# DVE's instructions on two SBUF inputs in a fused attention and FP4 MLP tail moved to PSUM operands, POOL and ACT

## The chip, the cores and the metric

The kernel runs on one core of one Trainium2 chip. The metric is the device time of an execution in microseconds (us), as the median of several runs. The core's engines are PE (TensorE, matmuls and transposes), DVE (VectorE), ACT (ScalarE), POOL (GpSimd) and SP (SyncE, which issues DMAs here). Each works through its own list of instructions in order; they wait for one another on semaphores.

## What is computed

Two transformer layers on 16 sequences of 512 tokens, width 128, each with attention and an MLP, and a layer norm after each of the four. The change touches the last three norms and the second layer, which the kernel computes in one phase, the tail:

```python
x = _layernorm(x + L0_attn(x))
x = _layernorm(x + L0_ffn(x))      # 8 experts, top 2; the tail adds the two experts' rows: N1
x = _layernorm(x + L1_attn(x))     # 16 heads of 64, rotary, distance bias: N2
x = _layernorm(x + L1_ffn(x))      # FP4 rounding of x, of h and of the weights: N3
def fp4_quant_dequant(x):          # blocks of 16
    scale = jnp.maximum(jnp.max(jnp.abs(xb), axis=-1, keepdims=True) / 6.0, 1e-12)
    xn = xb / scale
    return _GRID[jnp.searchsorted(_MID, jnp.abs(xn))] * jnp.sign(xn) * scale
gate, y = fp4_linear(x, w_gate), fp4_linear(x, w_up)     # 128 -> 352
return fp4_linear(jax.nn.silu(gate) * y, w_down)         # 352 -> 128
```

## The kernel before

Four phases run one after the other: loading and splitting x, attention 0, a norm, the experts (to about 1,090 us), then the setup of the tail's weights and, from 1,138 us on, `tail_phase` (L1170). The change lies in `tail_phase` alone.

**Batches, units, quarters.** A batch b is one sequence: 512 tokens in QT = 4 tiles of 128; there are 16. Attention 1 handles two heads at a time, a unit g, 8 units a batch. A unit has four quarters p, one for each tile of queries; t = 4g + p counts a batch's quarters from 0 to 31. Each engine's `step` is written out for every (b, g), two batches longer than there are batches, so that side work of earlier batches can follow. There is no planner: which piece stands in which quarter is written by hand in each engine's `slot_start`, `slot_end` or `unit_middle`, and each engine keeps that order.

**A quarter of attention.** PE computes the scores of the next quarter (L1340, two heads, float16 high and low parts in three passes), transposes the exponentials of this one (L1350), projects q and k of unit g+2 (p 0, 1), the output of unit g-2 (p 2) or v (p 3), and multiplies P by V for unit g-1 (L1362). DVE adds the bias to the scores and takes their maximum in one custom instruction a head (L1596), copies half of the transposed P (L1606), and in some quarters normalizes attention (L1628, before the reduction in p 0), adds the output to x (L1637, p 2) and inverts the denominators. ACT takes the exponentials (L1492) and copies the other half of P (L1501), q and k (L1475) and v (L1481). PE's next scores wait for the first exp of the quarter before, its transposes for both.

**Rotary, on three engines.** SP swaps halves of q and k by DMA, four DMAs each (L1854). POOL makes three tensor_tensor instructions of each of q and k for unit g+2 (`rope`, L1910 to L1913). For unit g+1, DVE casts to float16 (`rope_hi`, L1612, in quarters p 0 and 1) and POOL subtracts (`split_lo`, L1919). POOL's step is: split_lo of q, `unit_middle`, split_lo of k, rope. The scores of unit g+1 begin in PE's fourth quarter and wait for both split_lo. SP's queue also carries the rows of reciprocal denominators (L1861, L1870), the stores and the loads of x.

**Side work.** While attention 1 of batch b runs, three other batches pass through:
- b+1: POOL gathers the experts' rows (`gather`, L1929, eight indirect DMAs a batch in units 1, 3, 5, 6, two batches ahead, into a double buffer `got`); DVE adds them to x in eight scalar_tensor_tensor instructions on two SBUF tensors (`add_expert`, L1650, quarters 1 and 9). Norm N1 follows, and PE transposes x (L1406).
- b-1: norm N2, FP4 rounding of x (`largest_x`, `scale_x` L1698, `mag_x` on ACT, `round_x`, `scaled_x` on POOL L1940), transposes (L1395), then for each tile the gate's matmul (L1417), tanh and a copy on ACT (L1526, L1527), `gate_linear` on DVE (L1715, two SBUF tensors), the up matmul (L1423), `multiply` (L1722); at the end the block maxima and scales of h.
- b-2: FP4 rounding of h (POOL L1945, ACT L1535, DVE L1744 and L1748 in halves of two tiles, POOL L1951), transposes (L1375), the down matmuls (L1382), `add_y` (L1754), norm N3, store.

A norm is `count` and `variance` on DVE (L1655, L1660, L1662), one power on POOL (L1936), four small instructions on DVE (`newton`, L1669 to L1675), and four activations on ACT (L1508). All side matmuls and transposes share one PSUM bank, `side`; the other seven serve attention. At the start, gathers, add_expert, N1 and rotary of batch 0 stand ahead of the loop; in its last two rounds only side work is left.

## Time and profile before

| what | us |
|---|---|
| median of 3 runs (3477.12 to 3478.4) | 3477.81 |
| the profiled execution | 3476.0 |
| its span, first to last instruction | 3474.3 |
| PE busy | 2778.3 (80%) |
| DVE busy | 2562.4 (74%) |
| ACT busy | 1836.9 (53%) |
| POOL busy | 1910.9 (55%) |

Engine shares are of the span; an instruction that has been issued and cannot go on counts as busy, so a long DVE row may be work or waiting. The durations below come from the profiled execution, whose own time is 1.7 us above its span and 1.8 us below the runs' median. Times of single rows count from the start of its span. Quarters of batch 8 start around 2278.6 us.

### The profile page before, as it was taken

To read this page: it belongs to the slowest core of one execution; us is meant where nothing else is said; L and a number is where in the kernel's file an instruction comes from. 1 tells how busy PE (TensorE), PEld (TensorE's weight loads), DVE (VectorE), ACT (ScalarE), POOL (GpSimd) and SP (SyncE) were. 2 spreads that over 40 slices of the span, in tenths; PEclk is the share of its full clock that TensorE was granted. 3 is DMA by queue.
4 is the path that set the end of the run, shared out by engine and by line. 5 is a ranking of instruction groups with operands and counts; after the bars stand their busy time and mean duration, and the time that the engine had idled before them with its cause. 6 is when DMAs were issued, how large, how long until landed. Compare 5 with 4: busy or idle time off the path is not lost. (4 is left out here: it accounts for less than half of the span.)

```text
span 3474.3 us, 63837 instructions
## 1 busy us (share of the span) xinstructions
PE 2778.3 (80%) x19037; PEld 1522.2 (44%) x19038; DVE 2562.4 (74%) x5878; ACT 1836.9 (53%) x4278; POOL 1910.9 (55%) x1568
## 2 busy tenths in 40 slices
PE   2999740069992498998999989999899899998994
PEld 1333230058881244444444544444444444454452
DVE  5899972023335478889888898888888988888873
ACT  1444330046664466665665656656566566665661
POOL 0011204744441677767677667766676767766651
PEclk8999855589996699999999999999999999999995
DMA  3000042111111121211212212121121121221110
GB/s 110 1 0 0 1 147 116 52 50 57 57 57 38 47 64 51 62 47 51 56 51 56 57 50 58 50 56 55 45 64 47 52 56 52 56 57 47 53 44 9
DMA packets 163890, 180.59 MB, mean 52 GB/s; under 512 B 38128, under 2 KB 101552, under 8 KB 162352
## 3 DMA queue, kind: packets, MB, share of 16 engines
q1 hardware_dynamic: 135856, 151.22, 15.1%
q0 software_dynamic: 8192, 16.79, 1.7%
q10 hardware_dynamic: 19584, 9.44, 0.9%
q8 instruction: 124, 2.03, 0.2%
q14 instruction: 134, 1.10, 0.1%
HBM read 74.04 MB, written 36.18 MB: 32 GB/s over the span
## 5 line engine op out<-in xcount | busy, mean ns | idle before, releaser
L1596 DVE CUSTOM_DVE_ANT_0 a_score<-a_score,a_bias 128x512 f32<-128x512 f32 x1024 | 688.3, 713 | 240.0 <-PE a_score L1340 237.7
L1492 ACT ACTIVATE a_prob<-a_score,a_neg_max 128x512 f32<-128x512 f32 x1024 | 693.1, 686 | 289.2 <-DVE a_neg_max L1596 288.9
L1919 POOL TENSOR_TENSOR a_qk_lo<-a_qk,a_qk_hi 128x512 f16<-128x512 f32 x256 | 317.0, 1238 | 602.9 <-DVE a_qk_hi L1612 601.9
L1350 PE MATMUL a_turned<-ident,a_prob 128*128 128x128 f32 x4096 | 582.5, 287 | 0.0
L1362 PE MATMUL a_mixed<-a_pT,a_v 128*64 128x512 f32 x2048 | 555.9, 621 | 6.9 <-DVE a_attT L1628 6.9
L1350 PEld LDWEIGHTS a_turned<-ident,a_prob 128*128 128x128 f32 x4096 | 458.3, 145 | 226.8 <-issue 168.3
L1501 ACT ACTIVATE a_pT<-a_turned 128x512 f32<-128x512 f32 x512 | 305.7, 597 | 473.0 <-PE a_turned L1350 473.0
L1606 DVE COPY a_pT<-a_turned 128x512 f32<-128x512 f32 x512 | 350.9, 685 | 5.6 <-PE a_turned L1350 5.6
L1913 POOL TENSOR_TENSOR a_qk<-a_qk,a_qk_sw 128x512 f32<-128x512 f32 x256 | 332.0, 1297 | 20.1
L1910 POOL TENSOR_TENSOR a_qk<-a_qk,a_cc 128x512 f32<-128x512 f32 x256 | 328.1, 1282 | 11.3 <-DMA a_qk_sw<-a_qk 9.7
L1911 POOL TENSOR_TENSOR a_qk_sw<-a_qk_sw,a_ss 128x512 f32<-128x512 f32 x256 | 328.1, 1282 | 0.0
L1340 PE MATMUL a_score<-a_qk_hi 64*128 64x512 f16 x1024 | 204.0, 394 | 154.4 <-ACT a_prob L1492 145.2
L967 DVE TENSOR_TENSOR moe_rT_lo<-moe_rT_ps,moe_rT_hi 128x256 f16<-128x256 f32 x72 | 30.6, 425 | 323.4 <-ACT moe_rT_hi L926 323.4
L863 POOL TENSOR_TENSOR moe_h_lo<-moe_h,moe_h_hi 128x512 f16<-128x512 f32 x144 | 163.5, 1156 | 180.3 <-ACT moe_h_hi L939 180.3
L1340 PEld LDWEIGHTS a_score<-a_qk_hi 64*128 64x128 f16 x1024 | 50.5, 93 | 442.6 <-issue 230.5
L489 POOL TENSOR_TENSOR a_piece<-a_piece 128x512 f32<-128x512 f32 x16 | 24.7, 1545 | 379.5 <-ACT a_piece L401 379.5
L1492 ACT ACTIVATION_READ_ACCUMULATOR a_prob<-a_score,a_neg_max 128x1 f32 x1024 | 209.6, 205 | 0.0
L1340 PE MATMUL a_score<-a_qk_lo,a_qk_hi 64*128 64x512 f16 x1024 | 201.2, 388 | 0.0
L1340 PE MATMUL a_score<-a_qk_hi,a_qk_lo 64*128 64x512 f16 x1024 | 200.8, 387 | 0.0
L874 PE MATMUL moe_rT_ps<-ident,moe_in 128*128 128x128 f32 x144 | 30.1, 291 | 209.3 <-DMA moe_in<-moe_rows 189.5
L809 POOL DMA_INDIRECT moe_rows<-x_tok,moe_dest x128 | 122.8, 959 | 103.3 <-issue 103.3
L1362 PEld LDWEIGHTS a_mixed<-a_pT,a_v 128*64 128x64 f32 x2048 | 103.4, 136 | 146.4 <-issue 61.3
(300 smaller groups left out, 6426.9 us busy)
## 6 DMA issues: line engine op xcount, KB each, us to landing
a_qk_sw<-a_qk SPq DMA_DIRECT2D x1024, 64.0 KB, 2.0
a_rden_bc<-a_rden_rows SPq DMA_DIRECT2D x256, 128.0 KB, 2.9
moe_rows<-moe_zero SPq DMA_DIRECT2D x9, 1024.0 KB, 11.9
moe_in<-moe_rows SPq DMA_DIRECT2D x72, 128.0 KB, 2.1
moe_results<-moe_res ACTq DMA_DIRECT2D x72, 128.0 KB, 1.9
a_rden_rows<-a_rden_T SPq DMA_DIRECT2D x512, 1.0 KB
ld_stage<-in_xT_dram SPq DMA_DIRECT2D x16, 256.0 KB, 2.8
x_rows<-x_tok SPq DMA_DIRECT2D x16, 256.0 KB, 2.3
```

Of the source, the lines that this page charges most:

```text
L863: pool.tensor_tensor(h_lo[:, r, 2 * hf:2 * hf + 2, :], h32[:, hf, :].rearrange("p (c s) -> p c s", c=2), h_hi[:, r, 2 * hf:2 * hf + 2, :], ...
L1340: mm = pe.matmul(score[(2 * n + h) % 3][:, :], wq[rows, r, 0, q], xk[rows, r, 1, :], start=(a == 0), stop=(a == 2))
L1350: mm = pe.transpose(turned[h][:, c, :], prob[:, p % 2, h, c * P:(c + 1) * P], ident[:, :])
L1362: mm = pe.matmul(mixed[d, :], v32[:, c, d], pT[:, r, h, c, :], start=(c == 0), stop=(c == QT - 1))
L1492: act.activation(prob[:, p % 2, h, :], score[(2 * n + h) % 3][:, :], ACT.Exp, bias=neg_max[:, p, h:h + 1], scale=-1.0, accum_out=sums[:, g ...
L1501: act.activation(pT[:, g % 2, 0, :, p * P:(p + 1) * P], turned[0][:, :, :], ACT.Copy).then_inc(pT0_done, 1)
L1596: dve.tensor_tensor_reduce(out=bank[:, :], in0=bank[:, :], in1=bias[:, 2 * g + h, j:j + S], scale=-UNSCALE, scalar=BIG, op0=ALU.add, op1=A ...
L1606: dve.tensor_copy(pT[:, g % 2, 1, :, p * P:(p + 1) * P], turned[1][:, :, :]).then_inc(pT1_done, 1)
L1910: pool.tensor_tensor(a, a, cc[:, :], ALU.mult).then_inc(rope_step, 1)
L1911: pool.tensor_tensor(y, y, ss[:, :], ALU.mult).then_inc(rope_step, 1)
L1913: pool.tensor_tensor(a, a, y, ALU.add).then_inc(rope_step, 1)
L1919: pool.tensor_tensor(qk_lo[:, r, m, :], qk32[:, r, m, :], qk_hi[:, r, m, :], ALU.subtract).then_inc(rope_lo_done, 1)
```

## The change

All of it is in `tail_phase`.

- The casts `rope_hi` go from DVE to ACT, at the end of its quarters p 0 and 1, behind the exponentials.
- `add_expert` goes from DVE to POOL: for each of the two experts one multiplication of all four tiles by the broadcast gate, in place in `got`, and one addition, at the end of units 1 and 2. `got` has one buffer instead of two, and the gathers move to units 5, 6 (end) and 6, 7 (middle).
- The norms: DVE keeps `bn_stats` and `bn_aggr` (`moments`, all four tiles in one quarter). The epsilon, the power and the Newton steps are eight POOL instructions on 4 elements a partition, each waiting for the one before (`inverse_root`).
- FP4 of x: the scales are worked out in the `side` bank (quarter 14), the block product goes to POOL (`divided_x`, end of unit 3), ACT writes the magnitudes into `side` (quarter 19), and `round_x` reads them from there, both steps in quarter 19.
- FP4 of h: the same with `side`; magnitudes and rounding go tile by tile (quarters 3, 4, 5, 7), each magnitude waiting for the rounding before it, and `scaled_h` is in halves (units 1 and 3).
- `gate_linear` reads the gate from `side` instead of a copy; the copy on ACT goes, and `up_rows` waits for `gate_linear`. Gate and up stand one quarter later.
- turn_h, down and add_y stand one quarter earlier, turn_xq moves from quarter 19 to 22, N1 and N3 later.

```diff
@@ tensor
-                    pe.wait_ge(hq_done, b + 1)
...
+                pe.wait_ge(hq_done, 2 * b + i // 2 + 1)
...
+                if i == 2 and batch(b + 1):
+                    pe.wait_ge(x_step, X_STEPS * (b + 1) + X_SCALED)
...
-                pe.wait_ge(gate_read, 2 * (QT * b + i) + 2)
+                pe.wait_ge(swish_done, QT * b + i + 1)
...
-                if batch(b - 2) and t in (11, 13, 15, 17):
-                    turn_h(b - 2, (t - 11) // 2)
-                if batch(b - 2) and t in (12, 14, 16, 18):
-                    down(b - 2, (t - 12) // 2)
-                if batch(b - 1) and t == 19:
-                    turn_xq(b - 1)
+                if batch(b - 2) and t in (10, 12, 14, 16):
+                    turn_h(b - 2, (t - 10) // 2)
+                if batch(b - 2) and t in (11, 13, 15, 17):
+                    down(b - 2, (t - 11) // 2)
+                if batch(b - 1) and t == 22:
+                    turn_xq(b - 1)
...
@@ scalar
+            def rope_hi(b, g, m):
+                u = b * G + g
+                act.wait_ge(rope_step, 6 * u + 3 * m + 3)
+                wait(act, score_mm, T * (u - 1))
+                act.activation(qk_hi[:, g % 2, m, :], qk32[:, g % 2, m, :], ACT.Copy).then_inc(rope_hi_done, 1)
...
-                act.activation(linear[:, i % 2, :], side[:, 0:F], ACT.Copy).then_inc(gate_read, 1)
...
+                act.wait_ge(x_v_done, b + 1)
+                if batch(b - 1):
+                    act.wait_ge(y_added, QT * b)
...
+                act.activation(side[:, :], x_v[:, :], ACT.Abs, scale=GRID_STEP).then_inc(x_mag_done, 1)
...
+                if i == 0:
+                    act.wait_ge(h_mul, QT * (b + 1))
+                else:
+                    act.wait_ge(h_step, H_STEPS * b + H_SCALED + 2 * i)
+                act.activation(side[:, 0:F], h_v[:, i, :], ACT.Abs, scale=GRID_STEP).then_inc(h_mag_done, 1)
...
@@ vector
-                dve.scalar_tensor_tensor(block_view(x_v[:, :]), block_view(x[:, b % SLOTS_X, :, :]), -SHRINK,
-                                         over_block(x_inv[:, :]), ALU.mult, ALU.mult).then_inc(x_step, 1)
+                dve.reciprocal(other, one).then_inc(x_step, 1)
+                dve.tensor_copy(x_scale[:, :], one).then_inc(x_step, 1)
+                dve.wait_ge(x_step, X_STEPS * b + 3)
+                dve.tensor_scalar(x_inv[:, :], other, -SHRINK, None, ALU.mult).then_inc(x_step, 1)
...
+                dve.scalar_tensor_tensor(s, s, 1.0, side[:, 0:F], ALU.add, ALU.mult).then_inc(swish_done, 1)
...
+                v = h_v[:, i, :]
+                dve.scalar_tensor_tensor(v, side[:, 0:F], GRID_LEAST, v, ALU.max, ALU.add).then_inc(h_step, 1)
+                dve.wait_ge(h_step, H_STEPS * b + H_SCALED + 2 * i + 1)
+                dve.scalar_tensor_tensor(v, side[:, 0:F], GRID_LEAST, v, ALU.max, ALU.subtract).then_inc(h_step, 1)
...
@@ gpsimd
+                rows, part = x[:, b % SLOTS_X, :, :], got[:, :, k, :]
+                weight = gate[:, k, b * QT:(b + 1) * QT].unsqueeze(2).broadcast_to([P, QT, D])
+                pool.tensor_tensor(part, part, weight, ALU.mult).then_inc(moe_added, 1)
+                pool.wait_ge(moe_added, 4 * b + 2 * k + 1)
+                pool.tensor_tensor(rows, rows, part, ALU.add).then_inc(moe_added, 1)
...
+                pool.tensor_tensor(v, mv[m][:, :, 1], eps[:, :], ALU.add).then_inc(root_step[m], 1)
+                pool.tensor_scalar(o, mv[m][:, :, 0], -1.0, None, ALU.mult).then_inc(root_step[m], 1)
+                pool.wait_ge(root_step[m], ROOT_STEPS * b + 2)
+                pool.tensor_tensor(r, v, half[:, :], ALU.pow).then_inc(root_step[m], 1)
...
+                pool.wait_ge(root_step[m], ROOT_STEPS * b + 7)
+                pool.tensor_tensor(o, o, i, ALU.mult).then_inc(root_step[m], 1)
...
             def unit_middle(b, g):
+                if batch(b - 2):
+                    if g == 0:
+                        divided_h(b - 2)
+                    if g in (1, 3):
+                        scaled_h(b - 2, g // 2)
+                    if g == 5:
+                        inverse_root(N3, b - 2)
+                if batch(b - 1):
+                    if g == 2:
+                        inverse_root(N2, b - 1)
+                if g == 4 and batch(b + 1):
                     inverse_root(N1, b + 1)
+                if g in (6, 7) and batch(b + 2):
+                    gather(b + 2, g - 5)
+
+            def unit_end(b, g):
+                if g in (1, 2) and batch(b + 1):
+                    add_expert(b + 1, g - 1)
+                if g == 3 and batch(b - 1):
+                    divided_x(b - 1)
                 if g == 4 and batch(b - 1):
                     scaled_x(b - 1)
+                if g in (5, 6) and batch(b + 2):
+                    gather(b + 2, (0, 3)[g - 5])
```

## Rows read from the trace of the kernel before

**Rows 1.** The table of stretches: 13 batches, the pipeline, its last batch, the end.

```profile
core 0: us, PE busy (x) PEld busy (x) DVE busy (x) ACT busy (x) POOL busy (x), PEclk, DMA share, GB/s
1432.00:3263.00 1831.00, 1679.95 (x10971) 881.47 (x10968) 1578.55 (x3678) 1130.87 (x2755) 1271.25 (x1007) 0.97 0.19 53
1184.36:3388.93 2204.57, 2031.67 (x13342) 1063.83 (x13342) 1881.72 (x4415) 1371.42 (x3345) 1524.03 (x1210) 0.97 0.19 53
3263.00:3388.93 125.93, 123.07 (x829) 64.91 (x828) 105.47 (x259) 82.96 (x203) 75.55 (x57) 0.99 0.16 45
3388.93:3474.30 85.37, 40.81 (x128) 22.63 (x128) 32.19 (x83) 16.36 (x33) 14.97 (x8) 0.58 0.03 10
```

**Rows 2.** In order of time, PE in four quarters without a stall.

```profile
2303.14 0.39 PE L1340 MATMUL a_score<-a_qk_hi 64*128 64x512 f16 x2
...
2303.89 1.09 PE L1350 MATMUL a_turned<-ident,a_prob 128*128 128x128 f32 x8
...
2306.57 0.39 PE L1340 MATMUL a_score<-a_qk_hi 64*128 64x512 f16 x2
...
2317.15 0.39 PE L1340 MATMUL a_score<-a_qk_hi 64*128 64x512 f16 x2
```

**Rows 3.** In order of time, DVE and PE in quarter 2 of batch 8.

```profile
2287.92 4.06 DVE L1650 SCALAR_TENSOR_TENSOR tl_x<-tl_got,moe_gate,tl_x 128x128 f32<-128x128 f32 x4
...
2293.61 0.61 PE L1340 MATMUL a_score<-a_qk_hi 64*128 64x512 f16 x2 [3.16 <-ACT a_prob L1492]
...
2295.00 1.97 PE L1350 MATMUL a_turned<-ident,a_prob 128*128 128x128 f32 x8
```

**Rows 4.** Single lines: duration ns min/median/max.

```profile
L1698 DVE SCALAR_TENSOR_TENSOR m_x_v<-tl_x,m_x_inv x16: 692/4179/4507, 1359.3 to 3410.5; 128x512 f32<-128x512 f32 x16
...
L1936 POOL TENSOR_TENSOR tl_root<-tl_var,tl_half x48: 1006/1042/1628, 1155.0 to 3468.0; 128x4 f32<-128x4 f32 x48
```

**Rows 5.** In order of time, DVE and POOL in quarter 14 of batch 8.

```profile
2343.00 4.17 DVE L1698 SCALAR_TENSOR_TENSOR m_x_v<-tl_x,m_x_inv 128x512 f32<-128x512 f32 x1
...
2345.35 1.26 POOL L1911 TENSOR_TENSOR a_qk_sw<-a_qk_sw,a_ss 128x512 f32<-128x512 f32 x1
...
2346.70 1.60 POOL L1913 TENSOR_TENSOR a_qk<-a_qk,a_qk_sw 128x512 f32<-128x512 f32 x1
```

**Rows 6.** Groups in the 13 batches: xcount, busy us, mean ns, idle before.

```profile
L1913 POOL TENSOR_TENSOR a_qk<-a_qk,a_qk_sw 128x512 f32<-128x512 f32 x208 | 270.1, 1299 | 16.3
...
L1612 DVE CAST a_qk_hi<-a_qk 128x512 f16<-128x512 f32 x208 | 127.7, 614 | 0.0
...
L1650 DVE SCALAR_TENSOR_TENSOR tl_x<-tl_got,moe_gate,tl_x 128x128 f32<-128x128 f32 x104 | 105.4, 1071 | 0.0
...
L1698 DVE SCALAR_TENSOR_TENSOR m_x_v<-tl_x,m_x_inv 128x512 f32<-128x512 f32 x13 | 51.8, 3982 | 0.5
...
L1945 POOL TENSOR_TENSOR m_h_v<-m_h,m_h_inv 128x1408 f32<-128x1408 f32 x13 | 33.7, 2595 | 0.0
...
L1940 POOL TENSOR_TENSOR m_x_v<-m_x_v,m_x_scale 128x512 f32<-128x512 f32 x13 | 13.7, 1054 | 0.0
...
L1531 ACT ACTIVATE m_x_mag<-m_x_v 128x512 f32<-128x512 f32 x13 | 8.2, 628 | 0.0
```

**Rows 7.** The table of stretches, instructions on tl_root alone: DVE, POOL.

```profile
1432.00:3263.00 1831.00, 83.34 (x117) 47.84 (x39) 0.97 0.19 53
```

**Rows 8.** In order of time, DVE and ACT in the clean quarter from 2306.57.

```profile
2307.58 0.70 DVE L1596 CUSTOM_DVE_ANT_0 a_score<-a_score,a_bias 128x512 f32<-128x512 f32 x1 [0.35 <-PE a_score L1340]
...
2308.51 0.68 ACT L1492 ACTIVATE a_prob<-a_score,a_neg_max 128x512 f32<-128x512 f32 x1
...
2308.85 0.69 DVE L1606 COPY a_pT<-a_turned 128x512 f32<-128x512 f32 x1
```

**Rows 9.** In order of time, the start of the tail on DVE.

```profile
1151.06 2.31 DVE L1650 SCALAR_TENSOR_TENSOR tl_x<-tl_got,moe_gate,tl_x 128x128 f32<-128x128 f32 x8 [12.04 <-DMA tl_got<-moe_results,moe_dest]
```

More of the change, by code:

```diff
@@ L1388, in turn_xq @@
                 pe.wait_ge(xq_done, b + 1)
[L1389 to L1392 removed]
+                if batch(b + 2):
+                    pe.wait_ge(xT_lo_done, b + 3)
                 for i in range(QT):
@@ L1577, in step @@
                             exps(*after, 0)
+                    if p < 2 and exists(*after):
+                        rope_hi(*after, p)
                     slot_end(b, QT * g + p)
@@ L1584, in _ @@
                     copy_qk(0, g, m)
+            for m in range(2):
+                rope_hi(0, 0, m)
             exps(0, 0, 0)
@@ L1756, in slot_start @@
             def slot_start(b, t):
-                if batch(b - 2) and t in (13, 15, 17, 19):
-                    add_y(b - 2, (t - 13) // 2)
+                if batch(b - 2) and t in (12, 14, 16, 18):
+                    add_y(b - 2, (t - 12) // 2)
+                if batch(b - 1) and t == 14:
+                    scale_x(b - 1)
                 if batch(b - 1) and t in (24, 26, 28, 30):
-                    multiply(b - 1, (t - 24) // 2)
+                    gate_linear(b - 1, (t - 24) // 2)
+                if batch(b - 1) and t in (25, 27, 29, 31):
+                    multiply(b - 1, (t - 25) // 2)
             def slot_end(b, t):
                 if batch(b + 1):
-                    if t in (1, 9):
-                        add_expert(b + 1, t // 8)
-                    if t == 11:
-                        dve.wait_ge(moe_added, 2 * QT * (b + 2))
+                    if t == 15:
+                        dve.wait_ge(moe_added, 4 * (b + 2))
                         count(N1, b + 1, range(QT))
-                        variance(N1, b + 1)
-                    if t == 14:
-                        newton(N1, b + 1)
+                        moments(N1, b + 1)
                     if t == 21:
@@ L1821, in step @@
                         copy_p(b, g, p)
-                    if p < 2 and exists(*after):
-                        rope_hi(*after, p)
                     if p == 2:
@@ L1832, in _ @@
             dve.wait_ge(rden_zero, 1)
-            for k in range(2):
-                add_expert(0, k)
-            dve.wait_ge(moe_added, 2 * QT)
+            dve.wait_ge(moe_added, 4)
             count(N1, 0, range(QT))
-            variance(N1, 0)
-            newton(N1, 0)
+            moments(N1, 0)
             split_lo(0)
-            for m in range(2):
-                rope_hi(0, 0, m)
             maxima(0, 0, 0)
@@ L1933, in inverse_root, with add_expert @@
-            def inverse_root(m, b):
-                pool.wait_ge(var_done[m], b + 1)
-                wait(pool, fixed[m], 4 * b)
-                pool.tensor_tensor(root[m][:, :], var[m][:, :], half[:, :], ALU.pow).then_inc(root_done[m], 1)
+                                            ).then_inc(gathered, 16)
+            def add_expert(b, k):
+                if k == 0:
+                    pool.wait_ge(x_loaded[b % 2], 16 * (b // 2 + 1))
+                    pool.wait_ge(gathered, 32 * QT * (b + 1))
+                rows, part = x[:, b % SLOTS_X, :, :], got[:, :, k, :]
[3 more added lines that the diff above has]
+                pool.tensor_tensor(rows, rows, part, ALU.add).then_inc(moe_added, 1)
@@ L1981, in step @@
                         rope(*then, m)
-            pool.memset(half[:, :], -0.5).then_inc(half_set, 1)
-            pool.memset(hq[:, :, F:FP], 0.0).then_inc(pads, 1)
-            pool.wait_ge(half_set, 1)
+                unit_end(b, g)
+            pool.memset(half[:, :], -0.5).then_inc(constants, 1)
+            pool.memset(eps[:, :], LN_EPS).then_inc(constants, 1)
+            pool.memset(hq[:, :, F:FP], 0.0).then_inc(constants, 1)
+            pool.wait_ge(constants, 3)
             for i in range(QT):
                 gather(0, i)
+            for k in range(2):
+                add_expert(0, k)
             inverse_root(N1, 0)
```

297 lines of the change are left out of this document (125 added, 172 removed).

## The prediction, on record before the result

> **What bounds the kernel now.** I read the page's busy shares first: no engine is full over the span, so the average tells little. Then come a table of stretches, one batch in order of time, and groups of instructions. The stretches [rows 1] put 2,204.57 us, nearly two thirds of the time, into the pipeline of attention 1 and its side work, where PE is busy 2,031.67 us at a mean granted clock of 0.97. The 13 batches that carry all side work take 1,831.00 us, 140.8 us each, and PE stands still 151.05 us of that, 11.6 us a batch. The clock's missing 0.03 is 55 us more, 4.2 us a batch. So PE is the bound, with 15.8 us a batch of standing and half-speed work on top of about 125.
>
> How low PE can go is seen in four quarters without a stall [rows 2]: the score matmuls of the first start at 2303.14, those of the second at 2306.57, 3.43 us later, and those of the fifth at 2317.15. That is 14.0 us a unit, 112 a batch, which leaves 13 us of the 125 for the side matmuls.
>
> Where PE loses its time: DVE's four add_expert instructions take 4.06 us and hold up the next score reduction, and behind it exp on ACT; PE waits 3.16 us for that exp [rows 3]. After that gap the eight transposes take 1.97 us instead of 1.09 [rows 2, 3]: the clock has fallen from 2.4 to 1.2 GHz for some microseconds. The same happens with the second add_expert (quarter 9), and in a milder way in quarters 13 to 16 with scale_x and the Newton steps.
>
> Why those instructions are long is the heart of it. The eight add_expert instructions of the start, with POOL idle, take 2.31 us, 0.29 each [rows 9]; in the 13 batches one takes 1.07 [rows 6]. The block product of scale_x takes 692 ns at best and 4,179 in the median [rows 4]. All of these read two SBUF tensors. One product starts at 2343.00 and ends at 2347.17; POOL's instructions follow one another all the while, and it gets through only behind the first short pause that POOL makes, from 2346.61 to 2346.70 [rows 5]. The Trainium skill, "SBUF — State Buffer", section "Who interferes with whom", has it that a VectorE instruction with two SBUF inputs and a GpSimd instruction that reads SBUF exclude each other, the later one waiting for the first to finish. The row agrees on who blocks, but here one DVE instruction waits for more than one of POOL's. By the rule a block costs at most one POOL instruction, 1.3 us, and the product would take 2.0; by the row 4.17.
>
> **The change, part by part (per batch, from the 13 batches, [rows 6, 7]).** DVE loses add_expert, 105.4 / 13 = 8.1 us; the casts of rope_hi, 127.7 / 13 = 9.8; the block product, 51.8 / 13 = 4.0; the Newton steps that read the root, 83.34 / 13 = 6.4. That is 28.3 us of 121.4 (1578.55 / 13 [rows 1]), and the fourth Newton step and the variance additions come on top, some 2 us that I put at the same price. gate_linear, freed of its second SBUF operand, gets shorter, rounding h by quarters and the extra copies of the scales get longer, each by some tenths: together nothing. DVE comes to about 91 us.
>
> ACT gets 16 casts. The trace has no such cast from SBUF; the nearest row is the magnitude of x, 512 elements from SBUF in 628 ns, so 10.0 us. The four copies of the gate go, and the magnitudes of h come in four pieces instead of one: less than nothing together. From 87.0 (1130.87 / 13) to at most 97 us, under PE's 125.
>
> POOL gets add_expert as four instructions: two products at the broadcast price of 1,054 ns (scaled_x), two sums at 1,299: 4.7 us. divided_x is 1.05, the split of scaled_h 0.2. The three roots get seven small instructions each. No row shows one. Above, 1,042 ns is the median of the power on four elements [rows 4]; below, nothing excludes an instruction near zero. Two rows of the same form give the line between: 1,054 ns at 512 elements and 2,595 at 1,408, so 1.72 ns an element and 174 ns fixed. I take 0.18, plus the 0.08 us that POOL needs for a wait on itself [rows 5], so 0.26: a root takes 1.04 + 7 x 0.26 = 2.9 us. POOL goes from 97.8 (1271.25 / 13) to 97.8 + 4.7 + 1.25 + 21 x 0.26 = 109 us. Four gathers a batch are two DMA instructions each as before; they move to the ends of units 5 and 6 and the middles of 6 and 7, 2.5 us each with their issue, in units without a root except the fifth. [...]
>
> **Do the waits fit?** In a clean quarter [rows 2, 8] the score matmuls start at 0 (2306.57); DVE reduces from 1.01 and copies P until 2.97; the first exp runs from 1.94 to 2.62, the second follows it; the next scores start at 3.43 or later and need the first exp only. So DVE may be 0.7 us late, and has 1.5 us free between the copy and the next reduction (0.4 to 1.0 us in the quarters with add_out or normalize). The pieces as placed anew: round_h 1.1 us in quarters 3, 4, 5, 7; moments 1.25 in 8, 15, 20; round_x 1.3 in 19; scale_x 1.0 in 14, behind add_y; gate_linear waits for tanh in 24, 26, 28, 30 and makes the reduction up to 1.0 late, but up_rows lengthens those quarters by 0.8. Only quarter 31 (largest_h, scale_h, then normalize) exceeds its slack, by 0.2 us. On ACT a cast of 0.5 behind exp ends 0.35 us into the next quarter, with copy_qk at 0.85, ahead of the transposes' 1.44; waits in quarters 4 and 5 for rounding fit at about 1.0 and 1.35. SP's swaps stand behind the same waits as before. What is queued behind POOL's new steps: the second split_lo, which the fourth quarter's scores need 10.5 us into the unit; with the cast at 3.8, split_lo 1.16, a root 2.9 and split_lo again it is ready at 9.1. With all this I keep 1 us a batch for what I overlook. The last batch is the check in the trace: it has no add_expert and no first root, and PE stands still only 125.93 - 123.07 = 2.9 us [rows 1].
>
> **The sum.** Standing and slow clock in the pipeline are 172.9 + 55 = 228 us; 16 us of small waits and 4 us of warm-up stay: -208. Outside it I look for losses. At the start, DVE's 2.31 us for eight unblocked additions become POOL's 4.7, and the root's chain is 0.9 longer: +3 [rows 9]. At the end, 85.4 us [rows 1] with nothing to hide behind: up_rows waits for gate_linear instead of the gate's copy, 0.2 us in each of four; the rounding of h goes in series through one bank, which the halved last step on POOL gives back; the magnitudes of x wait until side is free, some 2.5; roots 0.9 once on the chain: +4. Net -201: 3,476.0 of the profiled execution becomes 3,275, and the runs' median lies 1.8 above it: **3,277 us**.
>
> [...] By free prices add_expert would lose 4.7 - 2.3 = 2.4 us a batch; what counts is the 8.1 us that it holds DVE, and POOL has 43 us free.
>
> **Rivals.** *The handoffs take back part.* ACT becomes a link: casts for POOL, magnitudes into the one side bank that PE's transposes, DVE's scales and sums share, all in order. For it: many links fit by tenths of a microsecond. Against: quarters 17 to 31 of today do such work without PE standing. At 3 to 4 us a batch instead of 1: 3,277 + 16 x 2.7 = 3,320 us.
>
> *POOL's roots hold the scores (the other side).* The root stands between the two split_lo of a unit. Free are about 4.4 us, 5.3 with the side matmuls of those quarters, so small instructions of up to 0.5 us cost nothing. At 0.8 us (a root of 6.6) three roots cost about 4 us a batch: 3,341. The gain of 12.6 us a batch is gone at 4.2 us a root, that is at 1.2 us an instruction; then the kernel is slower than before. At the power's longest, 1.63 us [rows 4], a root is 12.4 and the loss 7.1 each: 3,277 + 16 x 21.3 = 3,618 us. For it: the only POOL instruction on four elements costs 1.04. Against: that is a power, and the 174 ns of the two-row line.
>
> **Chances.** Forecast 0.73; handoffs 0.20; POOL's roots at a lesser price 0.04, past the turning point 0.03. Range 3,256 (no new wait at all: 21 us less) to 3,335 (the handoffs at 4.6 us a batch); the 0.07 of the roots and a little else is left out. A measurement of this kernel tells about 0.2% from no change: faster by more 0.96, within 0.01, slower 0.03.
>
> **What would show it.** Right: in the 13 batches about 126 us each, PE standing under 1.5 us a batch, granted clock 0.99 or 1.00; no DVE instruction with 4 elements over 0.3 us; DVE near 91, ACT 96, POOL 109 us a batch; POOL's small instructions near 0.2 us. Wrong: waits of ACT on POOL's rope or of PE on qk_lo of some us; small POOL instructions of 0.5 us and more; DVE instructions still stretched, which would mean that the second SBUF operand was not the cause.

## The result, and the profile after

The kernel after takes 3254.22 us in the median (3254.11 to 3254.9, 4 runs), the one before 3478.11; the ratio is 0.9357, with a 95% interval of 0.9341 to 0.9373. The forecast was 3,277 with a range from 3,256 to 3,335: the direction and the bound were right, and the time lies 1.8 us below the range.

The table of stretches of the kernel after: the 13 batches that carry all side work, the pipeline from the first copy of P to the last, and the end, as in [rows 1].

```profile
core 0: us, PE busy (x) PEld busy (x) DVE busy (x) ACT busy (x) POOL busy (x), PEclk, DMA share, GB/s
1417.87:3041.86 1623.99, 1623.67 (x10976) 850.57 (x10972) 1203.47 (x3265) 1219.53 (x2952) 1356.22 (x1358) 1.00 0.22 60
1189.99:3162.64 1972.65, 1969.86 (x13342) 1030.36 (x13342) 1451.19 (x3921) 1479.60 (x3581) 1620.48 (x1607) 1.00 0.22 60
3162.64:3253.17 90.53, 40.27 (x128) 22.44 (x128) 28.37 (x80) 16.01 (x35) 20.02 (x32) 0.57 0.03 9
```

PE is busy for 1623.67 of 1623.99 us in the 13 batches: 124.9 us each, 0.02 of it standing, at a granted clock of 1.00. Before it was 140.8 and 11.6 [rows 1]. The pipeline gave back 231.9 us. Of these, 170.1 are standing (172.90 before, 2.79 now), and 61.8 are PE's own busy time for the same 13,342 matmuls (2031.67 before, 1969.86 now), that is what the half clock had cost.

Groups in the 13 batches of the kernel after (busy, mean ns, idle before and its releaser):

```profile
L1342 PE MATMUL a_score<-a_qk_hi 64*128 64x512 f16 x832 | 162.3, 387 | 0.3 <-POOL a_qk_lo L1889 0.2
...
L1694 DVE SCALAR_TENSOR_TENSOR m_x_v<-tl_side,m_x_v 128x512 f32<-128x512 f32 x13 | 8.8, 680 | 0.0
...
L1912 POOL TENSOR_TENSOR tl_x<-tl_x,tl_got 128x512 f32<-128x512 f32 x26 | 33.1, 1274 | 2.0
...
L1910 POOL TENSOR_TENSOR tl_got<-tl_got,moe_gate 128x512 f32<-128x512 f32 x26 | 27.1, 1041 | 0.0
...
L1508 ACT ACTIVATE a_qk_hi<-a_qk 128x512 f16<-128x512 f32 x208 | 131.7, 633 | 0.0
...
L1919 POOL TENSOR_TENSOR tl_var<-tl_mv,tl_eps 128x4 f32<-128x4 f32 x39 | 7.9, 203 | 0.0
```

And the instructions on tl_root alone, as in [rows 7], all on POOL now:

```profile
core 0: us, POOL busy (x), PEclk, DMA share, GB/s
1417.87:3041.86 1623.99, 64.03 (x156) 1.00 0.22 60
```

The reader sees four things. The score matmuls, which stood before for exp behind a late DVE, wait 0.3 us in 1,624. A rounding of 512 elements whose magnitudes come from PSUM takes 0.68 us (L1694). A cast on ACT takes 0.63 us, the price taken from the magnitude of x. And POOL's small instructions take 0.20 us, which is what decided the rival of POOL's roots. A batch now holds DVE for 92.6 us (1203.47 / 13), ACT for 93.8 and POOL for 104.3; the forecast said 91, at most 97, and 109. POOL came out lower because its own rows got shorter as well once DVE no longer stood in their way: in the 13 batches qk_lo fell from 1,243 to 1,159 ns in the mean, a gather's issue from 1,044 to 972 and the power from 1,227 to 1,039.

What each stretch gave, with the memset of a_rden as the first instruction of the tail on DVE:

```
                             before     after    difference
ahead of the tail           1138.91   1141.37      +2.46
start, to the first P copy    45.45     48.62      +3.17
pipeline                    2204.57   1972.65    -231.92
end                           85.34     90.53      +5.19
span                        3474.27   3253.17    -221.10
```

The 2.46 us ahead of the tail are in code that the change does not touch. That point lies between 1138.2 and 1143.0 us in the profiled executions of this study, whatever the kernel.

### The profile page after: what moved, and what is told of

Its sections match the earlier page's. It is cut to its first block, busy times and chain, and to the rows that moved or that the text cites. A ratio compares the mean times of both kernels' runs of the same rounds, so it can differ in the third digit from the quotient of the medians.

```text
span 3253.2 us, 64128 instructions
## 1 busy us (share of the span) xinstructions
PE 2717.2 (84%) x19037; PEld 1490.0 (46%) x19038; DVE 2122.1 (65%) x5366; ACT 1945.7 (60%) x4518; POOL 2017.8 (62%) x2001
## 4 chain that ended last, share of the span: by engine, by line
PE 59%; POOL 3%; issue 1%; ACT 1%; DVE 1%; DMA 0%; SPq 0%; ACTq 0%; POOLq 0%; DVEq 0%
PE a_turned L1352 15%; PE a_mixed L1364 15%; PE a_score L1342 11%; PE a_work L1314 3%; PE a_work L93 2%; PE a_work L95 2%; PE a_work L94 2%; PE tl_side L1386 2%; PE tl_side L1417 1%; PE tl_side L1423 1%; PE tl_side L1379 1%; POOL tl_got L1899 0%; DMA a_qk_sw<-a_qk 0%; POOL a_qk_lo L1889 0%; POOL a_qk L1883 0%
## 5 line engine op out<-in xcount | busy, mean ns | idle before, releaser
L1352 PE MATMUL a_turned<-ident,a_prob 128*128 128x128 f32 x4096 | 560.3, 280 | 0.0
L1352 PEld LDWEIGHTS a_turned<-ident,a_prob 128*128 128x128 f32 x4096 | 439.3, 141 | 217.8 <-issue 209.3
L1889 POOL TENSOR_TENSOR a_qk_lo<-a_qk,a_qk_hi 128x512 f16<-128x512 f32 x256 | 296.8, 1160 | 239.9 <-ACT a_qk_hi L1508 237.2
L1883 POOL TENSOR_TENSOR a_qk<-a_qk,a_qk_sw 128x512 f32<-128x512 f32 x256 | 325.4, 1271 | 20.1
L926 ACT ACTIVATE moe_rT_hi<-moe_rT_ps 128x256 f16<-128x256 f32 x72 | 27.6, 383 | 248.1 <-PE moe_rT_ps L874 211.1
```

The lines of the kernel that those rows point to most:

```text
L1352: mm = pe.transpose(turned[h][:, c, :], prob[:, p % 2, h, c * P:(c + 1) * P], ident[:, :])
L1883: pool.tensor_tensor(a, a, y, ALU.add).then_inc(rope_step, 1)
L1889: pool.tensor_tensor(qk_lo[:, r, m, :], qk32[:, r, m, :], qk_hi[:, r, m, :], ALU.subtract).then_inc(rope_lo_done, 1)
```

## Experiments

Where a time of a quarter is given, it is the mean from one quarter's first score matmul to the next one's, over batches 4 to 12. A piece that DVE runs at the end of its quarter 1 makes PE's quarter 2 longer. All ratios are to the kernel before.

```
run                        us median   ratio (95% interval)        against after
after                        3254.22   0.9357 (0.9341 to 0.9373)
e1_expert_lumps              3313.64   0.9518 (0.9502 to 0.9534)    +59
e2_expert_spread             3250.49   0.9342 (0.9327 to 0.9358)     -4
e3_plain_short               3251.14   0.9343 (0.9327 to 0.9358)     -3
e4_plain_long                3297.42   0.9477 (0.9461 to 0.9492)    +43
e5_before_expert_pool        3394.58   0.9754 (0.9734 to 0.9774)   +140
e6_before_expert_spread      3410.52   0.9807 (0.9787 to 0.9826)   +156
e7_rope_dve                  3254.4    0.9357 (0.9342 to 0.9373)      0
e8_newton_dve                3270.23   0.9402 (0.9383 to 0.9421)    +16
e9_all_back_spread           3290.03   0.9459 (0.9443 to 0.9476)    +36
e10_root_long                3283.97   0.9448 (0.9432 to 0.9463)    +30
e11_drain_banks              3211.01   0.9240 (0.9226 to 0.9253)    -43
e12_placement_only           3357.79   0.9657 (0.9638 to 0.9676)   +104
```

**One part put back: add_expert on DVE, in lumps.**

```
+            def add_expert(b, k, i):
...
+                dve.scalar_tensor_tensor(row, got[:, i, k, :], gate[:, k, n:n + 1], row, ALU.mult, ALU.add
+                                         ).then_inc(moe_added, 1)
...
+                    for k, i in {t: [(t // 8, i) for i in range(QT)] for t in (1, 9)}.get(t, ()):
+                        add_expert(b + 1, k, i)
```

> The kernel after, with add_expert alone put back on DVE as it was before: four STT of 128x128 on two SBUF inputs in a row at the end of quarters 1 and 9; POOL loses 4.6 us a batch. Theory (these rows wait for POOL): each of the eight takes about 1.07 us in the stream and 0.29 us at the start, where POOL stands; the lumps of 4.3 us cost what quarters 2, 3, 10 and 11 lost before, some 10 us a batch, so +150 to +165 us: about 3,410 us. Rival (less work on DVE is all the gain): eight instructions of 0.29 us are 2.3 us a batch, well within DVE's idle 32 us: 3,254 to 3,260 us.

Measured: 3313.64 us, 59 more than after and not 160. Quarters 2 and 3 became 4.85 us longer, as expected for one lump. Quarters 10 and 11 did not change at all. The trace, in order of time, DVE and POOL at the first lump:

```profile
1553.67 5.87 DVE L1661 SCALAR_TENSOR_TENSOR tl_x<-tl_got,moe_gate,tl_x 128x128 f32<-128x128 f32 x4
...
1556.85 1.28 POOL L1895 TENSOR_TENSOR a_qk<-a_qk,a_cc 128x512 f32<-128x512 f32 x1
...
1558.09 1.31 POOL L1896 TENSOR_TENSOR a_qk_sw<-a_qk_sw,a_ss 128x512 f32<-128x512 f32 x1
1559.47 0.68 DVE L1615 CUSTOM_DVE_ANT_0 a_score<-a_score,a_bias 128x512 f32<-128x512 f32 x1
```

and at the second:

```profile
1585.82 1.04 POOL L1926 TENSOR_TENSOR tl_root<-tl_var,tl_half 128x4 f32<-128x4 f32 x1
...
1586.55 1.13 DVE L1661 SCALAR_TENSOR_TENSOR tl_x<-tl_got,moe_gate,tl_x 128x128 f32<-128x128 f32 x4
...
1586.94 0.27 POOL L1928 TENSOR_TENSOR tl_fix<-tl_var,tl_root 128x4 f32<-128x4 f32 x1
```

The four instructions are the same. Beside POOL's instructions on 512 and 1,408 elements they take 5.87 us, and beside POOL's root, whose instructions have four elements, 1.13, the pace of the start [rows 9]. The second lump takes that in every batch, the first 5.84 to 5.87 in every batch but the first two, in which POOL has no product of h yet. POOL is busy both times. What holds DVE is POOL streaming large tiles from SBUF, not POOL at work.

**The same pieces, one a quarter.**

```
-                    for k, i in {t: [(t // 8, i) for i in range(QT)] for t in (1, 9)}.get(t, ()):
+                    for k, i in {t: [(n // 4, n % 4)]
+                                 for n, t in enumerate((1, 2, 6, 9, 10, 11, 13, 15))}.get(t, ()):
```

> The same eight STT on DVE, but one each at the end of quarters 1, 2, 6, 9, 10, 11, 13 and 15. Theory: the rows are as long as in lumps (about 1.07 us each), since POOL is as busy; one such row fits a quarter's idle time on DVE (0.6 to 1 us) nearly, so each costs 0 to 0.4 us, +0 to +50 us, I take 3,275 us. If where the pieces stand is what gained (rival of placement), the lumps' loss is gone altogether: 3,254 us. If the rows' length is all that counts and there is no slack, +125 us: 3,380 us.

Measured: 3250.49 us, and no quarter is longer than in after. The single line (duration ns min/median/max):

```profile
L1661 DVE SCALAR_TENSOR_TENSOR tl_x<-tl_got,moe_gate,tl_x x128: 310/588/2141, 1150.3 to 2969.1; 128x128 f32<-128x128 f32 x128
```

The rows still wait: 588 ns in the median and up to 2,141, against 310 free. I had taken 3,275 us; the 3,254 of the rival, that the places are what gained, is what came out. So with the other parts of the change in place add_expert needn't have left DVE at all. One late row a quarter is absorbed by what is free in it.

**Load without the wait.** DVE gets added bn_stats of a constant, with one SBUF input, at the end of quarters 1 and 9: five of 128x128, then seven of 128x512.

```
+            def extra():
+                for i in range(7):
+                    dve.bn_stats(spare[:, i, :], bias[:, 0, 0:512])
...
+                    if t in (1, 9):
+                        extra()
```

> The kernel after with work added to DVE that computes nothing used: five bn_stats of 128x128 of a constant, one SBUF input, at the end of quarters 1 and 9, about 1.1 us each time, what four STT of add_expert take when POOL stands. Theory: DVE has the room, rows stay 0.22 us each beside a busy POOL: 3,254 to 3,258 us. If any load on DVE in those quarters costs, it shows here: over 3,270 us.

> The same place and kind of added work, but seven bn_stats of 128x512, some 4.5 to 5 us each time, the length that the blocked lumps of add_expert had. Theory: rows unstretched by POOL (all within some per cent of each other), and the time lost is that of the blocked lumps, about 10 us a batch: 3,400 to 3,430 us. So a lump costs by its length, and the wait for POOL costs only as it makes the lump long.

Measured: 3251.14 us with the short lumps of 1.05 us, nothing lost, as expected (it is 3 us under after although work was added, so a difference of that size says nothing here); 3297.42 with lumps of 4.24 us, where I had expected 3,400 to 3,430. Quarter 2 became 1.62 us longer and quarter 10 1.08, together 2.7 us a batch. The added group in the run with long lumps, from 1440 to 3000 us:

```profile
L1657 DVE BATCH_NORM_STATS2 tl_spare<-a_bias 128x6 f32<-128x512 f32 x175 | 106.0, 676 | 0.0
```

The rows are not stretched. A lump of 4.24 us beside free waits costs 1.1 to 1.6 us; before, lumps of 4.05 us cost 4.98 and 5.96. The lump alone is thus a quarter of the loss. For the first lump the traces show the rest. Before, the cast of qk_hi stands right ahead of it on DVE and waits as well:

```profile
2286.14 1.86 DVE L1612 CAST a_qk_hi<-a_qk 128x512 f16<-128x512 f32 x1
...
2291.91 0.69 DVE L1596 CUSTOM_DVE_ANT_0 a_score<-a_score,a_bias 128x512 f32<-128x512 f32 x1
```

and in the run with long lumps, in the same batch, there is only the lump:

```profile
2197.87 4.24 DVE L1657 BATCH_NORM_STATS2 tl_spare<-a_bias 128x6 f32<-128x512 f32 x7
2202.03 0.68 DVE L1616 CUSTOM_DVE_ANT_0 a_score<-a_score,a_bias 128x512 f32<-128x512 f32 x1
```

Up to the next score reduction DVE is held for 5.77 us before and for 4.16 here, 1.61 more, and quarter 2 grew by 3.22 us there and by 1.62 here, 1.60 more. The run with add_expert in lumps has no cast on DVE but a lump of 5.87, and its quarter 2 grew by 3.24. So quarter 2 pays for how long DVE is held in a row, whichever instructions hold it. What is left, 1.77 of the 4.98 us and 1.61 of the 4.85, stands in quarter 3 and is the clock's. In batch 8 PE had stood 3.16 and 3.17 us before that quarter; the clock granted in it was 0.54 and 0.66 in the mean, and the eight transposes took 1.97 and 1.58 us instead of 1.09. With the long plain lumps PE stood 1.55 us, the granted clock stayed at 1.00, and quarter 3 kept its 3.46 us. The second lump before looks alike, with a cast of 1.98 us ahead of it and transposes of 1.97 behind; its 5.96 us are not taken apart here.

**From the other side: before, with only add_expert changed.** In one run it goes to POOL (ends of units 0 and 1), in the other it stays on DVE, one piece in each of quarters 0, 1, 2, 6, 7, 9, 10 and 11.

```
+                if g in (0, 1) and batch(b + 1):
+                    add_expert(b + 1, g)
```

```
-                    if t in (1, 9):
-                        add_expert(b + 1, t // 8)
+                    if t in (0, 1, 2, 6, 7, 9, 10, 11):
+                        n = (0, 1, 2, 6, 7, 9, 10, 11).index(t)
+                        add_expert(b + 1, n // 4, (n % 4,))
```

> The kernel before with one part of the change: add_expert on POOL (two products and two sums of 128x512 a batch, at the end of units 0 and 1), all else as it was. The lump in quarter 1 of the kernel after with add_expert put back cost 4.85 us a batch, the one in quarter 9 nothing, as POOL stood there and the rows took 0.34 us. Here both lumps are of 4.05 us. Theory: quarters 2 and 3 give back their 4.98 us a batch; quarters 10 and 11 give back most of 5.96, but Newton's four small instructions and the counts stay there; I take 8 to 10 us a batch in all, 15 batches: 3,330 to 3,360 us. If POOL's 4.6 us more a batch make the rows that stay on DVE longer, less.

> The kernel before, with nothing moved off DVE: the eight STT of add_expert stand one each at the end of quarters 0, 1, 2, 6, 7, 9, 10 and 11 and not as two lumps of four. In the kernel after this placement made them free although they stayed on DVE (0.56 to 1.4 us each). Theory of length of a lump: most of the 10.9 us of quarters 2, 3, 10 and 11 comes back here too, 3,330 to 3,380 us; if rows on two SBUF inputs cost wherever they stand, little comes back: over 3,440 us.

Measured: 3394.58 and 3410.52 us, 84 and 68 us faster than before; I had expected 118 to 148 and 98 to 148. In both, quarters 2 and 3 are back at 3.68 and 3.46 us. In the run with POOL, from 1500 to 3000 us:

```profile
L1340 PE MATMUL a_score<-a_qk_hi 64*128 64x512 f16 x712 | 138.9, 387 | 69.7 <-ACT a_prob L1492 42.3 <-POOL a_qk_lo L1903 27.4
...
L1686 DVE SCALAR_TENSOR_TENSOR m_x_v<-tl_x,m_x_inv 128x512 f32<-128x512 f32 x11 | 50.7, 4605 | 0.4
```

PE now stands 27.4 us for POOL's qk_lo, 2.5 a batch, and the product of the x block, which stays, takes 4.6 us on average and not 4.0 [rows 6]. Part of what DVE gave up came back as a later and denser POOL: the rival of the handoffs, in a kernel that has only this one part. The change itself, with add_expert behind units 1 and 2, shows 0.2 us of that wait.

With the pieces spread, the gain is all in quarters 2 and 3. Quarters 7 to 12 together take 29.1 us, against 28.9 before, although no lump is left there: one late row a quarter is not absorbed when others that wait stand beside it. In quarter 10 of batch 8 the piece has Newton's rows behind it:

```profile
2283.57 0.89 DVE L1650 SCALAR_TENSOR_TENSOR tl_x<-tl_got,moe_gate,tl_x 128x128 f32<-128x128 f32 x1
...
2284.57 1.12 DVE L1671 SCALAR_TENSOR_TENSOR tl_fix<-tl_fix,tl_root 128x4 f32<-128x4 f32 x1
2285.72 1.19 DVE L1673 SCALAR_TENSOR_TENSOR tl_rstd<-tl_fix,tl_root 128x4 f32<-128x4 f32 x1
2286.95 1.19 DVE L1675 SCALAR_TENSOR_TENSOR tl_shift<-tl_mv,tl_rstd 128x4 f32<-128x4 f32 x1
```

That holds DVE for 4.6 us in a row, and PE's quarter 11 takes 7.22 us instead of 5.76.

**Two smaller parts put back on DVE**: the casts of qk_hi, and the sums of epsilon with Newton's steps (quarters 10, 17 and 22).

```
+                    if p < 2 and exists(*after):
+                        rope_hi(*after, p)
```

```
+                    if t == 17:
+                        newton(N1, b + 1)
...
+                    if t == 10:
+                        newton(N2, b - 1)
...
+                    if t == 22:
+                        newton(N3, b - 2)
```

> The kernel after with the two casts of qk_hi of each unit put back on DVE (0.6 us each on average before, up to 1.4 beside POOL), one each in the first two quarters of a unit, as before the change. POOL, which waits for the cast before its own qk_lo, is 10 us a batch away from its bound. Theory: a single row a quarter fits DVE's idle time; 3,250 to 3,262 us, no measurable change. The start may be some 0.2 us shorter or longer.

> The kernel after with the sum of variance and epsilon and the four instructions of Newton's step put back on DVE (quarters 10, 17 and 22), only the power left on POOL. Each of the five is 0.16 us where POOL stands, and the first of a row of four waits 1 to 2.5 us where POOL is busy. Theory: three lumps of 1 to 3 us a batch, in quarters where PE has FFN work beside (more idle time on DVE): 0 to 1 us each, 3,254 to 3,290 us, I take 3,262 us; start and end are some 1 us shorter each, as the small instructions take 0.16 us on DVE and 0.20 and a gap of 0.08 us on POOL.

Measured: 3254.4 and 3270.23 us. Put back alone, the 9.8 us of casts a batch that the forecast took off DVE cost nothing; before, one of them was part of what held DVE at each lump. Newton was worth 1.3 us a batch, in quarter 24 (0.79) and in 11 and 12. Its rows, from 1500 to 3000 us:

```profile
L1675 DVE SCALAR_TENSOR_TENSOR tl_rstd<-tl_fix,tl_root 128x4 f32<-128x4 f32 x35 | 27.8, 793 | 1.2
...
L1677 DVE SCALAR_TENSOR_TENSOR tl_shift<-tl_mv,tl_rstd 128x4 f32<-128x4 f32 x35 | 16.0, 456 | 1.2
```

Instructions on four elements, 793 and 456 ns in the mean for work of 0.16: their length is the wait.

**Everything back on DVE, in the places of the change.** add_expert spread, the casts, Newton, and the product in quarter 16; PSUM operands stay, and so do the smaller changes (rounding of h tile by tile, the scales worked out in PSUM, scaled_h in halves, one buffer for got), in both runs. Then, in a second run, the operands too go back to SBUF: the magnitudes to tiles of their own, the gate's linear half through a copy by ACT.

```
+                    if t == 16:
+                        divided_x(b - 1)
```

```
-                act.activation(side[:, 0:F], h_v[:, i, :], ACT.Abs
+                act.activation(h_mag[:, i, :], h_v[:, i, :], ACT.Abs
...
-                dve.scalar_tensor_tensor(s, s, 1.0, side[:, 0:F], ALU.add, ALU.mult)
+                dve.scalar_tensor_tensor(s, s, 1.0, linear[:, i % 2, :], ALU.add, ALU.mult)
```

> The kernel after with everything that left DVE for POOL or ACT put back on DVE (add_expert, the casts of qk_hi, the sums of epsilon and Newton's steps, the product of the x block), one piece a quarter: add_expert one STT each in quarters 1, 2, 6, 9, 10, 11, 13 and 15, Newton in 10, 17 and 22, the product in quarter 16. What stays of the change: rounding, magnitudes and gate with a PSUM operand, and the placement. add_expert spread cost 0, the casts 0, Newton 1.3 us a batch. Theory: rows that wait for POOL are cheap apart, but the product can't be spread, is 3 to 4.6 us long and costs 1.5 to 2 us, and Newton in quarter 10 now has an STT beside it: 3 to 5 us a batch, 3,295 to 3,330 us. If placement alone is the gain: 3,254 to 3,265 us. If load on DVE alone matters (31 us a batch more): about the time before, 3,400 us or more.

> The run with everything back on DVE, spread, and now also the operands: magnitudes and the gate's linear half in SBUF again (the magnitudes written there by ScalarE, the linear half copied there by it), so that the rounding and the gate read two SBUF inputs as before the change. Nothing of the change stays but where the pieces stand (and rounding of h in four tiles). With PSUM operands this gave 3,290 us, 36 us over after. If placement is nearly all of the gain: 3,290 to 3,310 us. If the PSUM operands carry the rest, some large part of the 188 us between that run and before comes back: over 3,350 us. I take 3,305 us: ten rounding rows of 0.5 to 0.7 us and four of the gate a batch, the longest of them, in quarters 3 to 7, beside POOL's product of 2.6 us.

Measured: 3290.03 us and 3357.79 us. The first is 5 us under its expectation, the second missed its own by some 50 us. In the first, the product that took 3,982 ns in the mean before [rows 6] takes 682 in the median, and never more than 684. The first run in order of time shows why:

```profile
1483.82 0.41 DVE L1622 CAST a_qk_hi<-a_qk 128x512 f16<-128x512 f32 x1
...
1484.15 0.68 DVE L1717 TENSOR_TENSOR m_x_v<-tl_x,m_x_inv 128x512 f32<-128x512 f32 x1
...
1484.31 1.54 POOL L1935 TENSOR_TENSOR a_qk_lo<-a_qk,a_qk_hi 128x512 f16<-128x512 f32 x1 [4.73 <-DVE a_qk_hi L1622]
```

POOL has stood 4.73 us, waiting for the cast of qk_hi. The product stands right behind that cast on DVE and begins before POOL does. Then it is POOL that waits: its qk_lo takes 1.54 us instead of 1.16. In quarter 14 the same product met POOL's rope, one instruction behind the other [rows 5]. What the first run does lose against after, 2.6 us a batch, stands in quarters 12, 18, 23 and 24, behind Newton's places: in batch 8 the four rows of quarter 17 took 0.15, 1.15, 1.26 and 1.20 us in a row. Newton alone on DVE had cost half of that.

In the run without PSUM operands, from 1500 to 3000 us:

```profile
L1766 DVE SCALAR_TENSOR_TENSOR m_h_v<-m_h_mag,m_h_v 128x352 f32<-128x352 f32 x44 | 62.6, 1423 | 1.5
...
L1733 DVE SCALAR_TENSOR_TENSOR m_swish<-m_swish,m_linear 128x352 f32<-128x352 f32 x48 | 43.9, 914 | 90.0 <-ACT m_linear L1528 90.0
...
L1365 PE MATMUL a_mixed<-a_pT,a_v 128*64 128x512 f32 x1450 | 391.2, 617 | 30.2 <-DVE a_attT L1639 30.0
```

The second rounding of h takes 1,423 ns where it takes 524 with its magnitudes in PSUM, and the gate's product 914 instead of 521. Quarters 4 to 9 together are 4.1 us longer, and PE stands 30 us for a late normalize (a_attT). Before the change these quarters lost 0.1 us with the rounding in halves, so the new places suit rounding from SBUF badly: the run shows what this placement gives without the rest, not the best that a placement could give.

**POOL's roots made longer.**

```
+                for n in range(14):
+                    pool.tensor_tensor(spare[:, n, :], half[:, :], eps[:, :], ALU.add)
```

> The kernel after with 14 more small instructions (128x4, constants) on POOL in each of the three roots a batch. At 0.20 us and up to 0.08 us of gap each a root lasts 5.7 to 6.8 us and not 2.9, and POOL works some 118 us of 124.9 a batch. The rival of POOL's roots gave a loss of 64 us to the forecast at such a length (0.8 us an instruction). Theory (the waits that I took for free have room): qk_lo and the products behind a root come 3 to 4 us later, and POOL has 15.8 us a batch to catch up; within the 2 us of room that a unit has, so it shows: 0 to 2 us a root, +10 to +90 us, I take 3,290 us. A result within 5 us of after would say that the roots had room for more than twice their length.

Measured: 3283.97 us, +30. Independent small instructions follow each other every 0.15 us, so a root became 4.91 us long (2.91 in after), less than I had expected. From 1500 to 3000 us:

```profile
L1343 PE MATMUL a_score<-a_qk_hi 64*128 64x512 f16 x760 | 148.1, 386 | 15.6 <-POOL a_qk_lo L1890 15.6
...
L1923 POOL TENSOR_TENSOR tl_spare<-tl_half,tl_eps 128x4 f32<-128x4 f32 x490 | 75.4, 201 | 0.0
```

Only quarters 10 and 11 grew, by 1.6 us together, and PE waits for qk_lo there. Of the 30 us, some 21 are in the pipeline; the rest is 2 us more at the start and 6 at the end, where the longer root stands on the chain. Quarters 10 and 11 belong to unit 2, which begins on POOL behind the first half of add_expert. The roots of units 4 and 5 took two more microseconds for nothing. The forecast's free 4.4 to 5.3 us for a root hold for those, not for this one.

**A version that beats both.** The start: add_expert, rope and qk_lo of the first unit on DVE. The drain: the FFN of the last two batches on the banks that attention has left, in a tighter order, and with POOL's products of the last batch tile by tile.

```
+        def h_mag_bank(b, i):
+            return (score[0][:, :], score[1][:, :], score[2][:, :], flat[0])[i] if b == LAST else side[:, :]
+        def turn_bank(b, i):
+            return (flat[1], work[:, :])[i % 2] if b >= LAST - 1 else side[:, :]
...
+                if batch(b - 2) and b - 2 >= LAST - 1 and t in (10, 11, 12, 13, 14):
+                    if t < 14:
+                        turn_h(b - 2, t - 10)
+                    if t > 10:
+                        down(b - 2, t - 11)
```

> A version meant to beat both: the kernel after, with its two ends changed. At the start add_expert, the six products and sums of rope and the two qk_lo of the first unit are on DVE, where POOL stands or gathers. In the drain the FFN work of the last two batches uses the banks that attention has left (magnitudes, gate, up, transposes and down sums each in banks of their own, and not all in the one spare bank), tile i+1 is transposed ahead of tile i's down projection, and POOL's products of the last batch go by tile. Theory: the middle stays at 124.9 us a batch; the start gains 5 to 9 us, the drain of 90.6 us, a chain of handoffs through one bank, loses 20 to 35 us: 3,212 to 3,230 us. If the drain is bound by the half clock of PE and not by the handoffs: 5 to 10 us from the drain, some 3,240 us.

Measured: 3211.01 us, ratio 0.9240 (0.9226 to 0.9253), 43 us under after. The table of stretches, pipeline and end, and DVE's first rows of the tail in order of time:

```profile
1180.78:3151.90 1971.12, 1968.50 (x13342) 1029.75 (x13342) 1450.91 (x3921) 1480.95 (x3581) 1623.27 (x1607) 1.00 0.22 60
3151.90:3209.20 57.30, 26.67 (x128) 18.67 (x127) 27.98 (x79) 15.73 (x35) 20.75 (x37) 0.81 0.05 14
```

```profile
1138.80 0.11 DVE L1862 MEMSET a_rden<- 128x64 f32 x1 [0.37 <-PEq L1091]
...
1168.34 0.69 DVE L1881 TENSOR_TENSOR a_qk<-a_qk,a_cc 128x512 f32<-128x512 f32 x1 [6.41 <-DMA a_qk_sw<-a_qk]
...
1180.78 0.69 DVE L1677 COPY a_pT<-a_turned 128x512 f32<-128x512 f32 x1 [0.35 <-PE a_turned L1380]
```

The end is 57.3 us instead of 90.5, the start 41.98 instead of 48.62, and the middle as in after (1971.1 and 1972.7). The end had been a chain of handoffs through one bank. Banks, order and tiles were changed together, and PE was granted more clock there (0.81 instead of 0.57); no run separates what each of them gave.

## Why the prediction missed, step by step

**What bounds the kernel.** Right. The forecast had PE's floor at about 125 us a batch, 112 of them from clean quarters; a batch takes 124.9 now, at a granted clock of 1.00.

**Why the rows are long.** Right for the rows that it named, and shown in both directions: the same instructions at 5.87 and 1.13 us in one batch, the product at 3,982 and 682 ns, rounding with magnitudes from SBUF and from PSUM at 1,423 and 524. That one DVE instruction waits for more than one of POOL's holds for the product, which stood through three of them (qk_lo from 2343.01 and two of rope, the second of which ended at 2346.61 [rows 5]). It doesn't hold for every row: in the first lump above four of DVE's instructions passed while four of POOL's did, its product of h, qk_lo and two of rope, and each of DVE's ended 0.14 to 0.15 us behind one of POOL's. Nor is a second SBUF operand needed. The cast of qk_hi reads one tensor and takes 0.41 us free, but 1.86 and 1.98 where POOL's products over 1,408 elements run beside it, twice a batch; a tensor_scalar on 32 elements took 4.06 us in the run with the pieces spread in before (2298.91), and 0.17 free. bn_stats, the added load above, did not wait (0.67 to 0.68 us each). Its other side is seen too: POOL's qk_lo came later than the product at 1484.31 and took 1.54 us. By the Trainium skill's rule ("SBUF — State Buffer", "Who interferes with whom") the later of two waits for the first; the trace agrees there and in the lump, and for the product of [rows 5], which waited through three, it takes more than that.

**The sum: the step that failed.** "16 us of small waits and 4 us of warm-up stay". Of the 172.9 us of standing that leaves 20 in the kernel; 2.8 stayed. The allowance for what I might overlook, 1 us a batch, was measured at 0.02. A second term of the same sum was too small: its 55 us of slow clock are 0.03 of the 1,831 us of the 13 batches, but they stand beside the 172.9 us of the whole pipeline, which is 2,204.57 us long. Over the 13 batches PE's busy time gave back 56.3 us (1679.95 before, 1623.67 now), as the forecast had it; over the pipeline it gave back 61.8. Together the two terms are 24 us in the pipeline, of -232 against -208. The start was right in size (+3 against +3.17), the end nearly (+4 against +5.2), and 2.5 us were added ahead of the tail.

**The range.** The low end was the forecast less the 20 us of waits that I had put in, as if the other terms were exact. With the clock's loss taken over the whole pipeline, 0.03 of 2,204.57 or 66 us, it would have been some 3,245.

**What the gain is made of: not what the forecast said.** It booked the 28.3 us that leave DVE as the source. The chain of runs says otherwise, in this order (another order may split it differently): places, with everything on DVE and the operands of rounding and gate in SBUF (and the smaller changes named there), 3478 to 3358 us, 120; PSUM operands, 3358 to 3290, 68; moving four pieces to POOL and ACT, 3290 to 3254, 36. More than half is placement, though the forecast listed the new places only to see whether they fit. Put back one by one, the casts cost 0, add_expert 0 if spread and 59 us if left in lumps, Newton 16.

**The rule against the move.** The forecast moved add_expert to POOL, since what it held DVE was worth more than its price there. The Trainium skill ("GPSIMD Engine Reference", "Elementwise — side-by-side cycle accounting") has the rule that elementwise work belongs on DVE. The sum that add_expert moved takes 1,274 ns on POOL, and spread on DVE the same work gave 3250.49 us, no slower than on POOL: with the right places the rule's side would have done as well.

**Rivals.** The handoffs took back nothing in the change; the run with add_expert alone on POOL shows that they can (27.4 us of waits for qk_lo). The roots: 0.20 us an instruction, as forecast, with less room in unit 2 than stated: 2.0 us more a root cost 30 us, 21 of them in the pipeline.

**The waits that were to fit.** Quarter 31 did not exceed its slack: 3.46 us, as before. All quarters of the steady batches stand at their floor.

## What to carry to other kernels

When two engines exclude each other for SBUF, look first at where the pieces stand, and only then at which engine runs them. A piece put right behind the instruction that the other engine waits for ran free, and a single late piece a quarter was absorbed where nothing else that waits stood beside it. Four in a row, or a cast or Newton's rows beside one, were not. Count how long the engine is held in a row, and look at the granted clock behind it. What can't choose its moment is what needs a PSUM operand or another engine. When the bound is an engine at nearly full use, take its floor from clean stretches, add up standing and slow clock over the same stretch, and let the range go down to that floor. Once the middle is at its floor, the ends are next: 33 us of the last 90 went when the handoffs through one bank were spread over those that stood empty and put in a tighter order.

## What was not expected of the hardware

- POOL's instructions on four elements don't hold DVE: four STT on two SBUF inputs took 1.13 us beside a power of 1.04 us and small products, as fast as with POOL idle.
- Independent small POOL instructions (128x4) follow every 0.15 us though each row reads 0.19 to 0.20; dependent ones every 0.28 (2.91 us for a root of eight, the power 1.04).
- A whole product of 128x512 behind the instruction that POOL waits for took 0.68 us in all 16 batches, and the price, 0.4 us, went to POOL's next instruction.
- A cast and a tensor_scalar, each with one SBUF input, waited for POOL too: 1.98 us for a cast of 128x512 (0.41 free), 4.06 for 128x32 (0.17 free).
